# Reordering the feed-forward steps of a hybrid attention / FFN / scan network: transposes, gated blocks, scans and down products

**Profile.** How to read it: one execution, slowest core, us unless ns; L and a number is a source line. 1 busy time by engine, 2 the same in 40 slices (tenths; PEclk the granted TensorE clock), 3 DMA queues, 4 the chain that set the end, 5 groups by cost and what they waited for, 6 DMA issues and landing times.

```text
span 804.6 us, 15155 instructions
## 1 busy us (share of the span) xinstructions
PE 752.3 (94%) x4556; PEld 648.2 (81%) x4556; DVE 661.9 (82%) x2168; ACT 587.4 (73%) x1451; POOL 467.6 (58%) x392
## 2 busy tenths in 40 slices
PE   4889989999999999999998999999999999999998
PEld 3878878878888888878887888877888788887887
DVE  4778999988999998899998999887676878777643
ACT  4258999987999987989887899985437576674232
POOL 0579999999999999999999999940000000000000
PEclk9599999999999999999999999999999999999999
DMA  9821101000000000100000210000000000000000
GB/s 228 257 73 39 24 13 22 14 14 21 21 21 14 21 15 17 24 21 14 19 17 15 65 23 14 21 14 14 1 2 1 0 1 1 2 15 13 27 27 27
DMA packets 20656, 23.97 MB, mean 30 GB/s; under 512 B 6848, under 2 KB 15488, under 8 KB 20192
## 3 DMA queue, kind: packets, MB, share of 16 engines
q1 hardware_dynamic: 19072, 20.85, 10.4%
q0 software_dynamic: 624, 2.12, 0.9%
q10 hardware_dynamic: 880, 0.04, 0.1%
HBM read 11.46 MB, written 2.10 MB: 17 GB/s over the span
## 4 chain that ended last, share of the span: by engine, by line
PE 60%; issue 12%; DVE 12%; ACT 9%; DVEq 0%; ACTq 0%
PE bank L672 12%; PE bank L674 11%; PE bank L673 11%; PE bank L1629 7%; ACT prob L910 5%; PE bank L1646 2%; PE bank L1643 2%; PE bank L1657 2%; PE bank L1659 2%; DVE pt_lo L1251 2%; DVE o_b L1257 2%; ACT prob L890 1%; ACT pt_hi L919 1%; DVE bias_m L1200 1%; PE bank L1592 1%
## 5 line engine op out<-in xcount | busy, mean ns | idle before, releaser
L823 POOL TENSOR_SCALAR hot<-raw_gu,lut 128x352 f32<-128x352 int32 x120 | 178.7, 1489 | 12.2
L829 POOL TENSOR_TENSOR total<-total,hot 128x352 f32<-128x352 f32 (+1 forms) x168 | 159.3, 948 | 14.0
L890 ACT ACTIVATE prob<-bank,bias_m 128x128 f32<-128x128 f32 (+3 forms) x256 | 135.6, 530 | 31.6 <-DVE bias_m L1200 30.6
L1200 DVE CUSTOM_DVE_ANT_0 bank<-bank,mask 128x128 f32<-128x128 f32 (+3 forms) x256 | 125.6, 494 | 20.8 <-issue 19.6
L910 ACT ACTIVATE prob<-prob,rden 128x128 f32<-128x128 f32 (+3 forms) x240 | 122.2, 553 | 6.5 <-DVE rden L1234 5.0
L1251 DVE TENSOR_TENSOR pt_lo<-bank,pt_hi 128x512 fp32r<-128x512 f32 x160 | 109.1, 682 | 12.7 <-ACT pt_hi L919 12.2
L1629 PE MATMUL bank<-ident,prob 128*128 128x128 f32 x640 | 98.8, 277 | 13.2 <-ACT prob L910 9.7
L919 ACT CAST pt_hi<-bank 128x512 fp32r<-128x512 f32 x160 | 94.3, 589 | 13.5 <-PE bank L1629 9.4
L1629 PEld LDWEIGHTS bank<-ident,prob 128*128 128x128 f32 x640 | 72.8, 140 | 30.5 <-ACT prob L910 23.3
L823 POOL TENSOR_SCALAR hot<-raw_dn,lut 128x352 f32<-128x352 int32 (+1 forms) x60 | 87.1, 1451 | 6.1
L672 PE MATMUL bank<-kt_hi,qt_hi 128*128 128x128 f32 (+3 forms) x256 | 86.7, 339 | 1.2 <-ACT prob L890 0.8
(11 more groups left out here) (213 smaller groups left out, 2044.9 us busy)
## 6 DMA issues: line engine op xcount, KB each, us to landing
o_b<-o_a SPq DMA_DIRECT2D x64, 128.0 KB, 2.2
x<-in_L_attn_a_x_dram SPq DMA_DIRECT2D x4, 512.0 KB, 7.7
wo_nat<-in_L_attn_a_wo_dram SPq DMA_DIRECT2D x1, 2048.0 KB, 14.2
out_dram<-x SPq DMA_DIRECT2D x16, 128.0 KB, 1.8
wqu<-in_L_attn_a_wq_up_dram SPq DMA_DIRECT2D x2, 768.0 KB, 8.3
wo_b<-wo_a SPq DMA_DIRECT2D x2, 512.0 KB, 4.3
wqr<-in_L_attn_a_wq_rope_dram SPq DMA_DIRECT2D x4, 192.0 KB, 7.1
raw_dn<-in_L_ffn_down_idx_dram POOLq DMA_DIRECT2D x1, 688.0 KB, 6.6
```

The lines of the kernel that those rows point to most:

```text
L823: nc.gpsimd.tensor_scalar((hot if v else total)[:, 0:n], raw[:, c:c + n], float(v), lut[:, v:v + 1], ALU.is_equal, ALU.mult).then_inc(lut_ ...
L829: nc.gpsimd.tensor_tensor(dst, total[:, 0:n], hot[:, 0:n], ALU.add).then_inc(lut_sum, 1)
L890: nc.scalar.activation(prob[:, n % 2, h, 0:w], bank[2 + h % 2][:, 0:w], ACT.Exp, bias=bias_m[:, n % 2, h:h + 1], scale=-1.0, accum_out=den ...
L1200: nc.vector.tensor_tensor_reduce(out=bank[2 + h % 2][:, 0:w], in0=bank[2 + h % 2][:, 0:w], in1=mask[:, TB * P - w:TB * P], scale=1.0, scal ...
```

**Timings so far.**

| what | value |
|---|---|
| time, median of 3 runs | 803.51 us (801.3 to 804.78) |
| span of the profiled execution | 804.6 us |
| PE (TensorE matmul) busy | 752.3 us (94%) |
| DVE (VectorE) busy | 661.9 us (82%) |
| ACT (ScalarE) busy | 587.4 us (73%) |
| chain that ended last | PE 60%, issue 12%, DVE 12%, ACT 9% |

**Reference program.**

```python
def ffn(x, lut, gate_idx, up_idx, down_idx):          # weights are looked up in a table of 16 numbers
    h = jax.nn.silu(x @ lut[gate_idx].T) * (x @ lut[up_idx].T)     # 688 hidden columns
    return h @ lut[down_idx].T

def scan_layer(x, W_in, W_out, log_A, W_dt, b_dt):
    xp = x @ W_in.T
    dt = jax.nn.softplus(xp @ W_dt.T + b_dt)
    a = jnp.exp(dt[..., None] * -jnp.exp(log_A))
    ys = linear scan over time of  s = a * s + xp
    return ys @ W_out.T

x = x + attention(layernorm(x))
x = x + ffn(layernorm(x))
x = x + scan_layer(layernorm(x))
x = x + ffn(layernorm(x))
```

**Modification.** No arithmetic is added or taken away; instructions are listed in another order. In steps 1 to 4 the transposes of the next input, which stood ahead of the down product, stand between its tiles 0, 1 and its tiles 2, 3. In step 0 and steps 5 to 7 they stay ahead of it, and in steps 5 to 7 the down product begins with blocks 0 to 3 of tiles 2 and 3 (`ffn_down_late`). On VectorE the blocks `hidden` move ahead of writing the next input (`xn`), the scans of step 5 stand later, and in steps 1 to 4 two of the four sums to x stand ahead of the low half of the next input. On ScalarE the logarithm of the softplus stands ahead of the high half of the next input. In step 0 two groups of weight transposes move ahead of the last attention projection, and VectorE's weight tasks stand behind the next gated block.

```diff
@@ -1082,11 +1082,11 @@
                     dt_abs(si, 0)
                     if so is not None:
                         y_high(so, 1)
+                    high(k, 4)
                     dt_abs(si, 1)
                     dt_relu(si, 0)
                     dt_relu(si, 1)
                     xp_copy(si)
-                    high(k, 4)
                     gate(k, 5)
                 else:
                     gate(k, 5)
@@ -1094,10 +1094,10 @@
                 high(k, 5)
                 if si is not None:
                     softplus(si)
+                    softplus_log(si)
                 if k + 1 < STEPS:
                     act_xt(ffn_xt(k + 1))
                 if si is not None:
-                    softplus_log(si)
                     table(ACT.Exp, 2 * si + 2)
                     decays(si)
                     table(ACT.Silu, 2 * si + 3)
@@ -1111,8 +1111,8 @@
                 gate(0, 2)
                 high(0, 1)
                 gate(0, 3)
+                high(0, 2)
                 act_tasks(act, L0, L0 + 2)
-                high(0, 2)
                 gate(0, 4)
                 act.wait_ge(pads, 5)
                 act_tasks(act, L0 + 2, S0 + 1)
@@ -1475,49 +1475,58 @@
                 else:
                     ffn_norm(k, TB, TB + 5)
                 low(k, 0)
-                if si is None and so is not None:
-                    scan(so, 0)
                 if si is not None:
                     ssm_norm(si, TB + 1 + RSQRT, LN_STEPS)
                 hidden(k, 1)
                 if si is None:
                     ffn_norm(k, TB + 5, TB + 1 + RSQRT)
+                if si is None and so is not None:
+                    scan(so, 0)
                 low(k, 1)
-                if si is None and so is not None:
-                    scan(so, 1)
                 if si is None:
                     ffn_norm(k, TB + 1 + RSQRT, LN_STEPS)
                 hidden(k, 2)
+                if si is None and so is not None:
+                    scan(so, 1)
                 low(k, 2)
                 if si is not None:
                     dve_xt(ssm_xt(si), 6, st_hi, st_lo)
                 if si is not None and so is not None:
                     scan(so, 0)
                 hidden(k, 3)
+                if si is None and so is not None:
+                    y_low(so)
                 low(k, 3)
                 if si is not None and so is not None:
                     scan(so, 1)
-                if so is not None:
+                hidden(k, 4)
+                if si is not None and so is not None:
                     y_low(so)
                 if si is not None:
-                    ffn_norm(k, 0, TB + 1 + RSQRT)
-                hidden(k, 4)
+                    ffn_norm(k, 0, TB)
                 low(k, 4)
                 if si is not None:
-                    ffn_norm(k, TB + 1 + RSQRT, LN_STEPS)
+                    ffn_norm(k, TB, TB + 1 + RSQRT)
                 hidden(k, 5)
                 low(k, 5)
+                if si is not None:
+                    ffn_norm(k, TB + 1 + RSQRT, LN_STEPS)
                 if so is not None:
                     ssm_add(so)
+                nxt = ssm_in_of(k + 1)
+
+                def add(t0, t1):
+                    for t in range(t0, t1):
+                        ffn_add(k, t)
+                        if nxt is not None:
+                            ssm_norm(nxt, t, t + 1)
+                if si is not None:
+                    add(0, 2)
                 if k + 1 < STEPS:
                     dve_xt(ffn_xt(k + 1))
                 if si is not None:
                     softplus_sum(si)
-                nxt = ssm_in_of(k + 1)
-                for t in range(TB):
-                    ffn_add(k, t)
-                    if nxt is not None:
-                        ssm_norm(nxt, t, t + 1)
+                add(0 if si is None else 2, TB)
 
             def dve_first():
 
@@ -1532,11 +1541,11 @@
                 ffn_norm(0, TB + 1 + RSQRT, LN_STEPS)
                 hidden(0, 2)
                 low(0, 2)
+                hidden(0, 3)
                 dve_tasks(dve, L0, L0 + 2)
-                hidden(0, 3)
+                hidden(0, 4)
                 low(0, 3)
                 dve_tasks(dve, L0 + 2, S0 + 1)
-                hidden(0, 4)
                 low(0, 4)
                 hidden(0, 5)
                 dve_xt(ffn_xt(1))
@@ -1757,7 +1766,7 @@
                     pe_slot(s, b, b + 1)
             for s in range(LEAD, UNITS + DEPTH):
                 if s == UNITS + DEPTH - 1:
-                    pe_tasks(pe, G0, G0 + 2)
+                    pe_tasks(pe, G0, G0 + 4)
                 pe_slot(s, BATCH - 1, None)
 
             def up(o, c0, cols):
@@ -1800,33 +1809,55 @@
                     if t % 2:
                         last.then_inc(so_mm, 1)
 
-            def ffn_down(k, si, inside=None):
-                for pair in range(0, TB, 2):
-                    if pair and inside is not None:
-                        inside()
-                    if pair and si is not None:
-                        pe.wait_ge(sp_act, 4 * si + 2)
-                        pe.wait_ge(sp_relu, CK * si + 2)
-                    for t in (pair, pair + 1):
-                        if pair == 0:
-                            pe.wait_ge(hf_s, (FT + 1) * k + FT + t)
-                        else:
-                            free_after(pe, f_add, TB * (k - 1) + t + 1)
-                        tt = slice(t * P, (t + 1) * P)
-                        for m in range(FT):
-                            pe.wait_ge(hlo_s, (FT + 1) * k + m + 1)
-                            split_mm(out_bank(t)[:, 0:DIM],
-                                     [(h_hi[:, m, tt], h_lo[:, m, tt], dn_hi[:, m, :], dn_lo[:, m, :])],
-                                     m == 0, False)
-                    pe.wait_ge(hlo_s, (FT + 1) * (k + 1))
-                    for t in (pair, pair + 1):
-
-                        tt = slice(t * P, (t + 1) * P)
-                        o = out_bank(t)[:, 0:DIM]
-                        nc.tensor.matmul(o, h_hi[0:UP0 + TAIL, FT, tt], dn_hi[0:UP0 + TAIL, FT, :],
-                                         start=False, stop=False)
-                        nc.tensor.matmul(o, h_hi[0:UP0 + TAIL, FT, tt], dn_lo[0:UP0 + TAIL, FT, :],
-                                         start=False, stop=True).then_inc(dn_mm, 1)
+            def down_blocks(k, t, m0, m1):
+
+                tt = slice(t * P, (t + 1) * P)
+                for m in range(m0, m1):
+                    pe.wait_ge(hlo_s, (FT + 1) * k + m + 1)
+                    split_mm(out_bank(t)[:, 0:DIM],
+                             [(h_hi[:, m, tt], h_lo[:, m, tt], dn_hi[:, m, :], dn_lo[:, m, :])],
+                             m == 0, False)
+
+            def down_tail(k, t):
+
+                tt = slice(t * P, (t + 1) * P)
+                o = out_bank(t)[:, 0:DIM]
+                pe.wait_ge(hlo_s, (FT + 1) * (k + 1))
+                nc.tensor.matmul(o, h_hi[0:UP0 + TAIL, FT, tt], dn_hi[0:UP0 + TAIL, FT, :],
+                                 start=False, stop=False)
+                nc.tensor.matmul(o, h_hi[0:UP0 + TAIL, FT, tt], dn_lo[0:UP0 + TAIL, FT, :],
+                                 start=False, stop=True).then_inc(dn_mm, 1)
+
+            def ffn_down(k, si, inside):
+
+                for t in (0, 1):
+                    pe.wait_ge(hf_s, (FT + 1) * k + FT + t)
+                    down_blocks(k, t, 0, FT)
+                for t in (0, 1):
+                    down_tail(k, t)
+                inside()
+                if si is not None:
+                    pe.wait_ge(sp_act, 4 * si + 2)
+                    pe.wait_ge(sp_relu, CK * si + 2)
+                for t in (2, 3):
+                    free_after(pe, f_add, TB * (k - 1) + t + 1)
+                    down_blocks(k, t, 0, FT)
+                for t in (2, 3):
+                    down_tail(k, t)
+
+            def ffn_down_late(k):
+
+                for t in (2, 3):
+                    pe.wait_ge(f_add, TB * (k - 1) + t + 1)
+                    down_blocks(k, t, 0, FT - 1)
+                for t in (0, 1):
+                    pe.wait_ge(hf_s, (FT + 1) * k + FT + t)
+                    down_blocks(k, t, 0, FT)
+                for t in (0, 1):
+                    down_tail(k, t)
+                for t in (2, 3):
+                    down_blocks(k, t, FT - 1, FT)
+                    down_tail(k, t)
 
             def pe_step(k):
                 si, so = ssm_in_of(k), ssm_out_of(k)
@@ -1842,11 +1873,16 @@
                 gate_up(k, 5)
                 if so is not None:
                     output_projection(k, so)
-                if k + 1 < STEPS:
-                    if si is not None:
+                if si is not None:
+
+                    def next_input():
                         pe.wait_ge(xp_cp, CK * si + 2)
-                    pe_xt(ffn_xt(k + 1))
-                ffn_down(k, si)
+                        pe_xt(ffn_xt(k + 1))
```

(6 more changed lines are left out.)

**Predicted.** The prediction took TensorE to bound the FFN steps, so only its waits could be won: 5.0 + 1.2 + 1.3 + 0.5 + 0.5 = 8.5 us, taking 803.5 to 795.0 us, range 791.5 to 799.0.

**After the run.** New time over old: 0.9829, so faster.

The changed kernel took 789.8 us (median of 4 runs, 788.41 to 791.99) beside 802.4 us before (median of 4, 799.99 to 804.78): a ratio of 0.9829 by the comparison of the runs, 95% interval 0.9801 to 0.9857 (the two medians alone give 0.984). Timed again later beside the kernel before, it took 792.7 us against 804.29, ratio 0.9852 (0.9834 to 0.987). So it is faster, by 12.6 us in the first medians and 11.6 in the second, and by more than was forecast.

The account below looks back on a forecast made before the run.

Parts of the forecast that it names:

- The bound: FFN steps: TensorE bounds them, with few gaps; the change can win only what its waits add up to.
- The failed step: FFN steps: gaps priced from wait rows, such as 5.0 us ahead of the transposes and 1.6 us in step 5.
- the four gaps ahead of the transposes: Steps 1 to 4, ahead of the next input's transposes: four waits of TensorE for xn should close, 5.0 us.
- step 5: Step 5: of a 1.6 us wait for a hidden block behind both scans, 1.2 us counted, one scan moving behind it.
- steps 6 and 7: Last steps: the later tiles hide a fraction of a microsecond each, about 0.5 us in all by estimate.
- The mechanism of steps 1 to 4: Steps 1 to 4: down product tiles 0 and 1 first, last hidden block ahead of xn, close the gap, 5.0 us.
- the forecast's first reason: Steps 1 to 4: tiles 0 and 1 of the down product go ahead of the transposes; part of the 5.0 us term.
- The rival: Four steps: the high half's 2.43 us delay overruns the second half of the down product; time near 803; within 0.5% 0.10.
- Step 0: Step 0: the 1.3 us wait for the last full hidden block should go, since the weight tasks now follow it.
- the last projection: Ahead of the last projection: two moved transpose groups fill the 1.1 us wait; 0.5 counted, as ScalarE and VectorE must drain them.
- The undersized terms: Forecast gains of 5.0 us (steps 1 to 4), 1.2 (step 5), 0.5 (last steps) and 0.5 (last projection).

**Why the forecast had the direction right and the size too small.**

The forecast was 795.0 us, a gain of 8.5, with 791.5 as the lower end of its range; 789.8 us was measured, and 792.7 when the change was timed again. The main cause of the gain is that TensorE stopped waiting in the FFN steps. From the start of the last values product of the attention to the end of the last matmul the kernel took 253.82 us before and 242.30 after, 11.5 less. With the new order in steps 1 to 4 alone the stretch is 6.1 us shorter, with the new order in step 0 and steps 5 to 7 alone 5.3 us, and the sum is the whole.

- **The bound.** That TensorE is the bound there, and that only its waits can be won, was right: VectorE and ScalarE were busy for 176.8 and 130.0 us of that stretch before and after, and it shrank by what TensorE no longer waits.
- **The failed step: gaps taken from the wait rows of the matmuls.** A wait row is a line of the profile that adds up an engine's idle time ahead of an instruction. The forecast took 5.0 us for the four gaps ahead of the transposes; they gave 6.1. It took 1.2 us for step 5, which gave 1.7, and 0.5, by an estimate, for steps 6 and 7, which gave 1.6. A wait row counts from the modelled end of the matmul before it, and a matmul of 256 columns shows 0.28 us where the next starts after 0.12. Such a gap is too small in its row by the difference, 0.16 us, and some short gaps are in no row. In step 3 the row says 1.04 us and the step became 1.46 us shorter. In step 7 two waits of the down product for the last hidden blocks, which the change fills with blocks of later tiles, made most of the 1.6 us. Of these four lines of the kernel before, the first wait is 0.89 us from start to start where 0.12 is usual, and its row says 0.61; the second is 0.38, and has no row:

```profile
793.47 0.28 PE L674 MATMUL bank<-dn_hi,h_lo 128*128 128x256 f32 x1
794.36 0.38 PE L672 MATMUL bank<-dn_hi,h_hi 128*128 128x256 f32 x1 [0.61 <-DVE h_lo L1410]
...
794.70 0.28 PE L674 MATMUL bank<-dn_hi,h_lo 128*128 128x256 f32 x1
795.08 0.38 PE L672 MATMUL bank<-dn_hi,h_hi 128*128 128x256 f32 x1
```

- **Where the missing gaps could be read.** The waits of the weight loads, a track that the forecast did not use, sum to 12.6 us before and 1.8 after from step 0 on: 10.8 us less, where these steps became 10.7 shorter. The Trainium skill, page Perfetto Trace Analysis, section "Tensor Engine Instruction (MATMUL, LD_WEIGHTS)", says that the end of a TensorE row is estimated from the instruction's size and not observed; the rows here, 0.28 us long with starts 0.12 apart, are in line with that.
- **The mechanism of steps 1 to 4 was incomplete.** The forecast closed the gap with the transposes behind tiles 0 and 1 and the last hidden block ahead of xn. With TensorE's order alone the kernel took 804.44 us, ratio 1.0015, no gain at all: the wait moved to the next step's first gated block, which needs tile 0 of the down product added to x, 3.8 us in four waits. With two of the four sums moved ahead on VectorE as well, it took 800.43 us and the stretch was 4.0 us shorter; the remaining orders of hidden blocks, xn and ScalarE's logarithm make up the other 2.1 of 6.1 us. The forecast did not name the sums at all. That its term still came out near is luck: the change moves them, and the forecast's first reason, the place of the transposes, gave nothing by itself. The transposes and the hidden block without the sums were not run.
- **The rival stayed away.** The forecast named one way to no gain: the high half of the next input, now behind the logarithm, would overrun the second half of the down product. It did not: in step 3 after the change the low half ends at 638.7 us and the next gated block starts at 640.85, 2.1 us later.
- **Step 0** gave 1.31 us (forecast 1.3), and the last projection 0.79 (forecast 0.5): ahead of the last projection 0.2 us of the 1.1 us wait are left, behind the two extra groups of transposes.
- **The rest is the start of the kernel, and its cause stays open.** The undersized terms, 3.0 us in sum, bring 795.0 to 792.0, inside the forecast's range; that the first measurement fell below the range comes from the other 2.2 us, which lie in short starts. The first four runs of the change had starts of 541.7 to 545.3 us (from the first instruction to the last values product: span less the 242.30 and the 2.63 us behind the last matmul). In 34 runs the kernel before took 541 to 550 us for it, taken the same way, the middle one 545.7; the forecast put nothing in its sum for this spread. In the repetition the change took 545.4 to 547.5 us, the median was 792.7 and the difference 11.6 us, which is the gain of the FFN steps alone. Whether the change makes short starts more frequent is open: they came in 5 of 12 runs with steps 1 to 4 in the new order (542.5 us or less), and in 3 of 62 others, a small count made after the fact.

**What to carry to other kernels.**

Price TensorE's gaps by the starts of its matmuls: the wait rows of the matmuls leave out what the modelled end covers, here 2.6 of 11.5 us. The waits of its weight loads came within 0.3 us of the starts for the whole change and for its two halves; with the transposes moved alone or with the two sums they were 0.6 to 0.8 us off. A wait that is taken off one engine's order moves to the next thing that is late: before transposes are shifted by a few microseconds, follow who must have freed the next output bank, since here the transposes alone gave nothing, and with two sums of 0.4 us moved as well they gave 4.0 us. The sums without the transposes were not run. And when two traces differ ahead of the change, cut the span at the change before explaining it.

**What the runs showed of the hardware.**

The start of the same program, from the first instruction to the last values product of the attention, varies by 8 us from run to run. Stretches of 5 us from 20 to 45 us, the kernel before first and the kernel after below (us; busy time and instructions of PE, PEld, DVE, ACT and POOL; granted clock; DMA share; GB/s):

```profile
20.00:25.00 5.00, 3.74 (x16) 3.74 (x17) 4.42 (x22) 0.73 (x4) 0.12 (x1) 0.51 1.11 382
...
35.00:40.00 5.00, 5.00 (x20) 4.54 (x20) 3.18 (x12) 0.37 (x1) 4.07 (x7) 0.50 0.81 220
40.00:45.00 5.00, 5.00 (x25) 4.41 (x25) 2.91 (x7) 2.41 (x5) 0.95 (x1) 0.61 0.59 203
```

```profile
20.00:25.00 5.00, 4.45 (x34) 4.04 (x33) 4.97 (x24) 2.44 (x13) 0.00 (x0) 1.00 1.11 381
...
35.00:40.00 5.00, 5.00 (x35) 4.74 (x35) 4.33 (x12) 2.23 (x5) 3.76 (x6) 0.85 0.84 244
40.00:45.00 5.00, 3.95 (x32) 3.12 (x31) 4.70 (x10) 2.75 (x7) 0.39 (x1) 1.00 0.49 183
```

In the trace before, TensorE ran at half of the full clock, 1.2 of 2.4 GHz, from 20 to past 40 us; in the trace after it was at 0.85 in the slice from 35 and at 1.00 from 40. The instructions are listed in the same order up to there. In the trace with the late rise the last values product of the attention started 6.2 us later. The other traces go part of the way with this. The mean granted clock from 20 to 45 us was 0.86 in the two traces with short starts (541.7 us, and 541.4 with steps 1 to 4 alone in the new order), and 0.52 in the trace before (547.9). But at a mean of 0.80 the other four traces lie anywhere from 544.8 us (step 0 and steps 5 to 7 alone) to 547.5 (the whole change timed again), so the clock in this stretch does not set the start alone. What else does was not isolated.
